# Routed experts: all sixteen on every token, or the two chosen ones on sorted rows

**Profiler page.** One profiled execution on the slowest core, in us unless ns is written; L12 is line 12 of the kernel. 1 busy time (PEld: TensorE's weight loads), 2 busy tenths in 40 slices (PEclk: granted clock), 3 DMA queues, 4 the chain that ended last, 5 costly groups with the idle time before them and its releaser, 6 DMA issues. The chain is left out here.

```text
span 2575.9 us, 37506 instructions
## 1 busy us (share of the span) xinstructions
PE 2189.8 (85%) x13232; PEld 1656.1 (64%) x13232; DVE 1439.2 (56%) x3315; ACT 1161.8 (45%) x3028; POOL 948.6 (37%) x721
## 2 busy tenths in 40 slices
PE   6899999999986977777447875778999997999997
PEld 5687887888764763222245653447887875677775
DVE  3345444444454249999765555437899897422223
ACT  3565565565565237655533003215666666111112
POOL 4535234333301215666210001024555552555552
PEclk8999999999998988998767887779999998999999
DMA  2101001010004000000001000150000000322221
GB/s 86 42 17 41 26 17 42 25 42 17 17 1 145 25 6 1 0 1 0 7 17 50 3 3 19 71 197 1 1 2 1 1 1 1 125 88 86 86 86 58
DMA packets 20334, 93.66 MB, mean 36 GB/s; under 512 B 3314, under 2 KB 4338, under 8 KB 15778
## 3 DMA queue, kind: packets, MB, share of 16 engines
q1 hardware_dynamic: 20148, 91.26, 10.1%
HBM read 89.15 MB, written 2.10 MB: 35 GB/s over the span
## 5 line engine op out<-in xcount | busy, mean ns | idle before, releaser
L741 DVE TENSOR_TENSOR gqa_out_t_lo<-bank,gqa_out_t_hi 128x256 fp32r<-128x256 f32 x128 | 54.3, 425 | 306.6 <-ACT gqa_out_t_hi L643 306.6
L1114 PE MATMUL bank<-ssm_read_out,ident 128*128 128x512 f32 x256 | 155.4, 701 | 65.5 <-POOL ssm_read_out L1212 54.8
L1212 POOL TENSOR_TENSOR ssm_read_out<-ssm_state,ssm_c_row 128x512 f32<-128x512 f32 x128 | 167.4, 1308 | 94.6 <-DVE ssm_state L1313 91.0
L2474 POOL TENSOR_TENSOR moe_w_lo<-moe_weights,moe_w_hi 128x1536 fp32r<-128x1536 f32 x40 | 139.9, 3498 | 104.0 <-DVE moe_w_hi L2608 104.0
L629 ACT ACTIVATE gqa_scores<-gqa_scores,gqa_denominators 128x128 f32<-128x128 f32 (+1 forms) x256 | 102.7, 448 | 148.0 <-DVE gqa_denominators L733 148.0
L259 PE MATMUL bank<-ident,norm_normed 128*128 128x128 f32 x256 | 57.3, 412 | 120.3 <-ACT norm_normed L234 120.1
L400 POOL TENSOR_TENSOR gqa_q_sq<-gqa_q_t 128x512 f32<-128x512 f32 x64 | 66.7, 1042 | 249.0 <-ACT gqa_q_t L598 246.2
L1313 DVE TENSOR_TENSOR_SCAN ssm_state<-ssm_decay,bank 128x512 f32<-128x512 f32 x128 | 155.3, 1214 | 2.2 <-ACT ssm_decay L1196 1.6
L2315 POOL TENSOR_TENSOR mla_queries_t<-mla_queries_t,mla_rotated 64x256 f32<-64x256 f32 x128 | 92.8, 725 | 167.0 <-DVE mla_rotated L2360 167.0
L1114 PEld LDWEIGHTS bank<-ssm_read_out,ident 128*128 128x128 f32 x256 | 45.2, 208 | 139.3 <-POOL ssm_read_out L1212 114.5
L259 PEld LDWEIGHTS bank<-ident,norm_normed 128*128 128x128 f32 x256 | 50.2, 219 | 127.7 <-ACT norm_normed L234 117.6
(11 more groups left out here) (396 smaller groups left out, 6947.1 us busy)
## 6 DMA issues: line engine op xcount, KB each, us to landing
moe_weights<-in_w SPq DMA_DIRECT2D x40, 768.0 KB, 4.2
gqa_weights<-in_Wqkv SPq DMA_DIRECT2D x8, 1536.0 KB, 6.6
gqa_weights<-in_Wo SPq DMA_DIRECT2D x8, 1024.0 KB, 5.0
mla_w_out<-in_w_out SPq DMA_DIRECT2D x4, 1024.0 KB, 6.8
branch<-in_w_out SPq DMA_DIRECT2D x4, 1024.0 KB, 10.5
mix_w_qkv<-in_Wqkv SPq DMA_DIRECT2D x3, 1024.0 KB, 4.9
mla_w_q_up_t<-in_w_q_up_nope_t SPq DMA_DIRECT2D x2, 1536.0 KB, 8.4
ffn_down_int<-in_down SPq DMA_DIRECT2D x11, 256.0 KB, 2.7
```

The lines of the kernel that those rows point to most:

```text
L1114: nc.tensor.matmul(bank[Y + i][:], ident[:], hc[:, u % READS, :], start=(n == 0), stop=(n == STATES - 1)).then_inc(S["y_mm"], 1)
L1212: nc.gpsimd.tensor_tensor(hc[:, u % READS, :], hs[:, u % SCANS, :], c_row[:, (u // 2) % CS, :], ALU.mult).then_inc(S["read"], 1)
L2474: nc.gpsimd.tensor_tensor(w_lo[:, n % RING], stage[:, n % STAGE], w_hi[:, n % RING].bitcast(FP32), ALU.subtract).then_inc(S["w_lo"], 1)
```

**Starting point.**

| | before |
|---|---|
| median time of 3 runs | 2569.76 us (2569.53 to 2572.79) |
| profiled execution | 2577.68 us, its span 2575.9 us |
| granted PE clock, mean | 0.923 of full speed |
| PE busy over the span | 2189.8 us (85%), 13232 matmuls |
| PEld busy | 1656.1 us (64%) |
| DVE, ACT, POOL busy | 1439.2, 1161.8, 948.6 us |
| read from HBM, written | 89.15 MB, 2.10 MB |

**Task.**

```python
gu_s = x2 @ shared_w_gate_up.T                      # shared: 512 -> 2 * 512 -> 512
g_s, u_s = jnp.split(gu_s, 2, axis=-1)
shared_out = jax.nn.silu(g_s) * u_s @ shared_w_down.T
logits = x2 @ gate_w.T                              # 16 experts
probs = jax.nn.softmax(logits, axis=-1)
topk_vals, topk_idx = jax.lax.top_k(probs, 2)
topk_vals = topk_vals / jnp.sum(topk_vals, axis=-1, keepdims=True)
combine = jnp.sum(jax.nn.one_hot(topk_idx, 16, dtype=x2.dtype) * topk_vals[..., None], axis=1)
gu = jnp.einsum('th,eih->eti', x2, w_gate_up)       # per expert 512 -> 2 * 128
g, u = jnp.split(gu, 2, axis=-1)
act = jax.nn.silu(g) * u
out_e = jnp.einsum('eti,ehi->eth', act, w_down)     # 128 -> 512
moe_out = jnp.einsum('eth,te->th', out_e, combine)
result = moe_out + shared_out
```

**Change tried.** The first half of the new `moe_ffn` computes the shared part as before, 4 units for each half of the tokens. Meanwhile DVE picks each token's two experts, a few small matmuls count the tokens ahead of it that chose the same expert, and every (token, choice) gets a slot; the slots of an expert begin at a multiple of 128. 31 tiles of 128 slots hold any distribution of 2048 choices over 16 experts. POOL sends the normalised token rows to their slots in DRAM by 16 indirect DMAs. The second half takes the tiles in turn: it loads 128 rows, turns them on PE, applies the expert of the tile and stores the results. The expert's number is read from SBUF into a register of PE, which addresses the gate and up weights (all experts are in SBUF), and into one of SP, which loads the down weights. The matmuls of the tiles are plain float32, not split. At the end 16 indirect DMAs take each token's two result rows back, and DVE adds them to the shared part with their gates. The slots in DRAM are zeroed during the fifth layer, weights are loaded ahead during the norm, and all norms write their normalised rows into `branch` instead of a tensor of their own.

The removed lines of the old `moe_ffn` are those printed above and are left out here, as are parts of the new one that are the old one's code for the shared units.

```diff
+SLOT_TILES = 31
...
+        self.by_slot, self.results = (nc.dram_tensor("moe_" + n, (SLOT_TILES * P, C), FP32, kind="Internal").ap()
+                                      for n in ("by_slot", "results"))
+        self.rows_zeroed = self.sem("rows_zeroed")
...
-        tmp = sb("normed", [P, NT, C])
+        tmp = chip.branch
...
+            sp.wait_ge(S["zero"], 1)
+            for s in range(SLOT_TILES):
+                sp.dma_start(chip.by_slot[s * P:(s + 1) * P, :], zero[:]).then_inc(chip.rows_zeroed, 16)
+            sp.wait_ge(chip.rows_zeroed, 16 * SLOT_TILES)
...
+def moe_ffn_early(chip, scope):
+    experts = sb("experts", [P, E, GU])
...
+    def sync(sp):
+        sp.dma_start(gw[:], d["gate_w7"]).then_inc(S["in"], 16)
+        for n in range(2):
+            sp.dma_start(stage[:, n], d["w7"][n]).then_inc(S[f"w{n}"], 16)
+        sp.dma_start(before[:], d["earlier7"]).then_inc(S["consts"], 16)
+        sp.dma_start(steps[:], d["steps7"]).then_inc(S["consts"], 16)
+        for n in range(2, SC):
+            sp.wait_ge(S["w_lo"], n - 1)
+            sp.dma_start(stage[:, n % 2], d["w7"][n]).then_inc(S[f"w{n}"], 16)
+        for e in range(E):
+            sp.dma_start(experts[:, e], d["w7"][SC + e][:, 0:GU]).then_inc(S["experts"], 16)
+    def split(pool, n):
+        pool.wait_ge(S[f"w{n}"], 16)
+        w = stage[:, n % 2]
+        nc.gpsimd.tensor_copy(w_hi[:, n], w).then_inc(S["w_hi"], 1)
+        pool.wait_ge(S["w_hi"], n + 1)
+        nc.gpsimd.tensor_tensor(w_lo[:, n], w, w_hi[:, n].bitcast(FP32), ALU.subtract).then_inc(S["w_lo"], 1)
+    def gpsimd(pool):
+        for n in range(2):
+            split(pool, n)
...
-def moe_ffn(chip):
+def moe_ffn(chip, early):
...
+                def send(t):
+                    for k in range(2):
+                        nc.gpsimd.indirect_dma_start(
+                            out=by_slot, out_offset=bass.IndirectOffsetOnAxis(ap=rows[:, 2 * t + k:2 * t + k + 1], axis=0),
+                            in_=branch[:, t, :], in_offset=None).then_inc(S[f"sent{2 * t // NT}"], 16)
+                for n in range(2, U):
+                    split(pool, n)
+                hidden_low(0)
+                pool.wait_ge(chip.rows_zeroed, 16 * SLOT_TILES)
+                pool.wait_ge(S["placed"], 1)
+                for n in range(1, UNITS):
+                    send(n - 1)
+                    if n == UNITS - 1:
+                        send(n)
+                    hidden_low(n)
...
+                def ranks():
+                    pe.wait_ge(S["picked"], 1)
+                    pe.wait_ge(S["consts"], 32)
+                    nc.tensor.matmul(bank[7][:, 0:(NT + 1) * E], before[:], both[:].rearrange("p t e -> p (t e)"),
+                                     start=True, stop=False)
                     for t in range(NT):
+                        later = bank[7][:, (t + 1) * E:(NT + 1) * E].rearrange("p (t e) -> p t e", e=E)
+                        ins = nc.tensor.matmul(later, ones[:], both[:, t:t + 1, :].to_broadcast([P, NT - t, E]),
+                                               start=False, stop=(t == NT - 1))
+                    ins.then_inc(S["rank"], 1)
+                def down(n):
+                    pe.wait_ge(S["h_lo"], n + 1)
                     for j in range(4):
+                        if n == 0 and j == 3:
+                            pe.wait_ge(S["ranked"], 1)
+                        if n == U:
+                            pe.wait_ge(S["y"], j + 1)
+                        a = (slice(0, P), n % 2, slice(j * P, (j + 1) * P))
+                        ins = split_matmul(nc, bank[4 + j][:], (h_hi[a], h_lo[a]),
+                                           (w_hi[:, n % U, GU:], w_lo[:, n % U, GU:]), n % U == 0, n % U == U - 1)
+                        if n % U == U - 1:
+                            ins.then_inc(S["y_mm"], 1)
+                    if n % U < U - 1:
+                        ins.then_inc(S["down"], 1)
+                    else:
+                        pe.wait_ge(S["y_mm"], 4 * (n // U + 1))
+                        pe.sem_inc(S["down"], 1)
+                gate_up(0)
+                for n in range(1, UNITS + 1):
+                    if n < UNITS:
+                        gate_up(n)
+                    if n == 1:
+                        ranks()
+                    down(n - 1)
...
+                    if n == U or n == UNITS:
+                        half = n // U - 1
+                        act.wait_ge(S[f"sent{half}"], 16 * NT)
+                        for j in range(4):
+                            act.wait_ge(S["y_mm"], 4 * half + j + 1)
+                            nc.scalar.activation(branch[:, 4 * half + j, :], bank[4 + j][:], ACT.Copy).then_inc(
+                                S["y"], 1)
...
+                tt(both[:, 0:NT, :], r1, r2, ALU.add).then_inc(S["picked"], 1)
+                chain(tt(ix[:], t1, t2, ALU.add))
+                chain(nc.vector.reciprocal(ix[:], ix[:]))
+                chain(tt(t1, t1, ix[:], ALU.mult))
+                chain(tt(t2, t2, ix[:], ALU.mult))
+                hidden(0)
+                total, held, upto = load[:, 0, :], load[:, 1, :], load[:, 2, :]
+                spare = p.rearrange("p t e -> p (t e)").rearrange("p (e c) -> p e c", c=8)
+                dve.wait_ge(S["rank"], 1)
+                chain(nc.vector.tensor_copy(total, bank[7][:, NT * E:(NT + 1) * E]))
+                chain(tt(spare, total.unsqueeze(2).to_broadcast([P, E, 8]),
+                         counts.unsqueeze(1).to_broadcast([P, E, 8]), ALU.is_gt))
+                chain(red(held, spare, AX, ALU.add))
+                dve.wait_ge(S["gw"], 4)
+                chain(nc.vector.tensor_tensor_scan(upto, load[:, 3, :], held, 0.0, ALU.mult, ALU.add))
+                chain(tt(held, upto, held, ALU.subtract))
+                place = p
+                stt(out=place, in0=held.unsqueeze(1).to_broadcast([P, NT, E]), scalar=float(P),
+                    in1=bank[7][:, 0:NT * E].rearrange("p (t e) -> p t e", e=E), op0=ALU.mult,
+                    op1=ALU.add).then_inc(S["ranked"], 1)
+                dve.wait_ge(S["ranked"], 1)
+                chain(tt(r1, r1, place, ALU.mult))
+                chain(tt(r2, r2, place, ALU.mult))
+                slot = both[:].rearrange("p t e -> p (t e)")[:, 0:2 * NT].rearrange("p (t k) -> p t k", k=2)
+                chain(red(slot[:, :, 0], r1, AX, ALU.add))
+                chain(red(slot[:, :, 1], r2, AX, ALU.add))
+                nc.vector.tensor_copy(rows[:].rearrange("p (t k) -> p t k", k=2), slot).then_inc(S["placed"], 1)
+                for n in range(1, 3):
+                    hidden(n)
+                passed = big[:].rearrange("p a t e -> p (a t e)")[:, 0:SLOT_TILES * E].rearrange("p (s e) -> p s e", e=E)
+                chain(tt(passed, upto.unsqueeze(1).to_broadcast([P, SLOT_TILES, E]),
+                         tiles.unsqueeze(2).to_broadcast([P, SLOT_TILES, E]), ALU.is_le))
+                first = both[:].rearrange("p t e -> p (t e)")[:, 0:SLOT_TILES]
+                dve.wait_ge(S["placed"], 1)
+                chain(red(first, passed, AX, ALU.add))
+                chain(nc.vector.tensor_scalar(first, first, float(E - 1), None, ALU.min))
+                nc.vector.tensor_copy(at[:], first).then_inc(S["at"], 1)
+                for n in range(3, UNITS):
+                    hidden(n)
+        shared.close()
...
+            @block.sync
+            def _(sp):
+                def load(s):
+                    if s >= IN:
+                        sp.wait_ge(T["x_tr"], s - IN + 1)
+                    sp.dma_start(xr[:, s % IN, :], by_slot[s * P:(s + 1) * P, :]).then_inc(T[f"x{s % IN}"], 16)
+                def load_down(s):
+                    if s >= IN:
+                        sp.wait_ge(T["y_mm"], s - IN + 1)
+                    e = sp.value_load(at[0:1, s:s + 1], min_val=0, max_val=E - 1)
+                    sp.dma_start(wd[:, s % IN, :], d["down7"][bass.DynSlice(e * P, P), :]).then_inc(T[f"d{s % IN}"], 16)
+                def store(s):
+                    sp.wait_ge(T["y"], s + 1)
+                    sp.dma_start(results[s * P:(s + 1) * P, :], y[:, s % OUT, :]).then_inc(T[f"stored{s % OUT}"], 16)
+                sp.wait_ge(S["at"], 1)
+                sp.wait_ge(S["sent0"], 16 * NT)
+                sp.wait_ge(S["sent1"], 16 * NT)
+                for s in range(2):
+                    load(s)
+                for s in range(SLOT_TILES + IN):
+                    if s + 2 < SLOT_TILES:
+                        load(s + 2)
+                    if s < SLOT_TILES:
+                        load_down(s)
+                    if s >= IN:
+                        store(s - IN)
+            @block.tensor
+            def _(pe):
+                def turn_rows(s):
+                    pe.wait_ge(T[f"x{s % IN}"], 16 * (s // IN + 1))
+                    if s >= 2:
+                        pe.wait_ge(T["x_t"], s - 1)
+                    for k in range(KC):
```

(254 more changed lines are left out.)

140 lines of the change are left out of this document (139 added, 1 removed).

**Estimate beforehand.** PE was taken to bound the expert layer; 2570 - 289 (units) + 121 (tiles) + 8 (change) + 32 (end) + 10 (routing, ranks) - 3 (preloaded weights) = 2449 us, range 2405 to 2500 us.

**Effect.** Faster: a run takes 5.8% less time than it did.

The changed kernel takes 2422.52 us (median of 4 runs, 2419.34 to 2423.07) where the kernel before takes 2571.28 us on the same chip (4 runs, 2569.53 to 2573.32): 148.8 us less, ratio 0.9419, 95% interval 0.9402 to 0.9435. The forecast was 2449 us, with 2405 to 2500 us as the range. The profiled execution of after has a span of 2417.4 us. The profiled execution of before, at 2577.68 us, lies 6.4 us above the median of its runs, so that the two traces differ by 158.5 us.

The account below looks back on a forecast made before the run.

Parts of the forecast that it names:

- The tiles: 31 expert tiles in series with the shared part: 3.2 us of PE work each, 3.9 us with the register read, 121 us.
- the forecast that the DMA supplies a tile in less time than PE needs: Three 256 KB transfers a tile; 768 KB land in 4.2 us, 256 KB in 2.7 us, so the DMA sustains a tile.
- The way in which the prediction thought the kernel could become slower: Reads, loads and handoffs not overlapped, PE clock halved: 8.5 us a tile, 264 us for 31, 2592 us; slower 0.03.
- 0.7 us a tile for the read of the expert's number: Reading the expert's number into a register holds up PE once a tile; 0.7 us allowed, priced by no row.
- Change to the tiles: Between shared part and tiles: last scatter, first load and first trip through the pipeline add about 8 us.
- The end: After the tiles: last store lands in 2.7 us, then 16 indirect gathers at some 1.8 us each on POOL's queue, 29 us.
- The wait for the routing chain: In the shared part, down one unit behind instead of three: PE waits for DVE, plus rank matmuls, about 10 us.
- The weights loaded ahead: Preloaded weights give about 3 us back where PE is half busy at clock 0.70.
- Zeroing and expert loads: They fall where the DMA is mostly idle and cost nothing.
- the removal: 32 of the 40 units go: 1216 matmuls on PE's path at 0.238 us, 289 us less.

**Why the prediction held, and which of its steps failed.**

**The main cause.** The kernel is 148.8 us faster because PE, which had no free time in this layer, no longer runs the 32 expert units. Taking those units alone out of the kernel before gave 2284.4 us, 290.8 us less; the prediction had 1216 matmuls at 0.238 us, 289 us. What replaces them costs 137 us (2421.5 us with a constant for each tile's expert, less 2284.4 us): an eighth of the expert work, 2048 chosen pairs of token and expert in place of 16384, but still 47% of the time. That is where the rest of the gain went.

An eighth of 290.8 us would be 36 us; the 31 tiles alone take 97 us. They have 3968 slots for the 2048 pairs, and a slot is dearer than a token was: 3.14 us for 128 slots are 24.5 ns each, where 38 matmuls at 0.238 us for 512 tokens were 17.7 ns. The tiles are turned on PE, and their matmuls are plain float32 instead of three split products. The other 40 us are the change to the tiles, the end of the layer and a longer norm ahead of it.

**The tiles: the mechanism was right, the size too large.** The prediction took the matmul times from the distances of the seventh layer's plain float32 matmuls and came to 3.2 us a tile, and added 0.7 us for a register read (below); the trace shows 3.14 us in all. That PE sets this pitch was tested: with half of the gate and up matmuls left out the kernel took 2401.0 us, 20.5 us less than with constants, and only then did PE wait for the transfers, at a DMA share of 0.93 and a pitch of 2.6 us. With all matmuls the share is 0.82 and PE has no gap, so the forecast that the DMA supplies a tile in less time than PE needs held, with little to spare. Its ground was thin: the 4.2 us in which one transfer of 768 KB landed before are longer than a tile, and what counts is that the transfers of several tiles overlap. The way in which the prediction thought the kernel could become slower, handoffs and loads that do not overlap and a tile of 8.5 us, did not come about: PE has no gap in the tiles, at a granted clock of 1.00.

**The step that failed: 0.7 us a tile for the read of the expert's number.** It was an allowance that no row supported, and the tiles do not have it: with constants in place of the reads the kernel took 2421.5 us (ratio 0.9403, 0.9386 to 0.942), with them 2422.5 us (0.9419, 0.9402 to 0.9435), and the pitch is 3.14 us in both traces. The intervals leave room for a few microseconds, not for 22. This accounts for 22 us of the 26.5 us by which the forecast was too high. How long a read takes, and what hides it, was not measured; that the pitch does not grow by it is shown.

**Change to the tiles.** The prediction had 8 us for the last scatter, the first load and the filling of the pipeline. From the last shared matmul to the last tile's copy out of PSUM it is 103.9 us, of which 31 tiles are 97 us: 7 us. In 3.55 us of them PE waits for the first rows.

**The end.** The prediction had 2.7 us for the last store and 29 us for the gathers, 32 us. The trace has 2.9 us and 27.4 us. POOL issues a gather every 1.24 to 1.67 us, and DVE, with two sums and the statistics for each 128 tokens, waits 0.2 to 0.6 us for most pairs: the two keep almost the same pace. The 1.8 us that the prediction gave a gather came from no row and was a little too much. With gathers and sums left out the kernel took 2398.3 us, 23 us less than with constants; from the last tile's copy to the last norm it is then 7.4 us instead of 31.0 us, most of it the statistics of the branch, which the gathers hide.

**The wait for the routing chain: mis-sized.** The prediction had 10 us, for PE waiting on DVE's choice of the experts and for the small matmuls of the ranks. The 8 shared units with the ranks take 70.4 us, against 288 matmuls at 0.238 us, 68.5 us, and the rank matmuls by themselves fill 2.0 us, so that next to no wait is left. DVE's operations of the chain take 0.16 to 0.29 us each, and the choice of experts ends 6 us after the turned logits are there, while PE is busy with the first two units.

**The weights loaded ahead: wrong sign.** The prediction counted 3 us back. Logits started 1.3 us later in the trace of after than in that of before, though the norm ahead began 4.9 us earlier: that norm took 26.4 us instead of 20.7. In it POOL now splits weights, and DVE's sums of the stream are held up meanwhile, as the first lines below, of after, show; the line behind them is such a sum in the trace of before.

```profile
2175.62 3.76 POOL L2460 TENSOR_TENSOR moe_shared_lo<-moe_shared_in,moe_shared_hi 128x1536 fp32r<-128x1536 f32 x1
2176.01 0.68 DVE L184 BATCH_NORM_STATS2 norm_stats<-stream 128x6 f32<-128x512 f32 x1
...
2176.62 3.32 DVE L197 TENSOR_TENSOR stream<-stream,branch 128x512 f32<-128x512 f32 x1
```

```profile
2178.47 0.67 DVE L193 TENSOR_TENSOR stream<-stream,norm_normed 128x512 f32<-128x512 f32 x1
```

The sum takes 0.67 us in before; here it ends at 2179.94 us, 0.56 us after POOL's operation. The Trainium skill, SBUF — State Buffer, section "Who interferes with whom", states that a DVE tensor_tensor with both inputs in SBUF contends with GpSimd's reads, and that the one that comes second is blocked until the first has finished. The trace agrees: the sum is held until POOL's operation ends, and the statistics, with one input, take their usual 0.68 us beside the same operation.

Four DVE steps of this norm are longer than in before, all while POOL works: by 0.7 us, 1.1 us, 1.3 us (two sums) and 2.65 us, together the 5.7 us. The norm takes 20.7 us in the two traces without the weights loaded ahead and 26.4 us in that of after and of the kernel with constants. No kernel with the weights loaded ahead left out POOL's splitting, so that the cause rests on these traces. A split of the gate weights just ahead of the logits was held up in the same way, 1.40 us instead of 0.23 us.

**Zeroing and expert loads.** They were forecast to cost nothing. With the zeroing, four traces reach the norm ahead of the layer at 2162.9 to 2169.7 us; without it, two reach it at 2164.2 and 2167.8 us. So it costs nothing that this scatter shows, though the DMA share reaches 0.99 between 1380 and 1400 us. The expert loads bring the share to 0.99 between 2180 and 2200 us; no run left them out.

The terms together: too much by 22 us for the reads, 2 for the tiles' matmuls, 1 for the change to the tiles, 8 for the routing wait, 4 at the end (32 us against 30.3, less 2.2 of last statistics that are gone) and 2 at the removal; too little by 10 us for the norm and the start of the layer. That is 29 us net, where the measured median lies 26.5 us under the forecast. That the forecast is no farther off is in part luck: the 10 us of the other sign offset a quarter of what was too much. The terms also mix medians and single traces. Between the two traces alone, which differ by 158.5 us and not by 148.8, the units give 3.5 us more, and 4.9 us lie ahead of the layer.

**What to carry to other kernels.**

When the busy engine has no gap, count its instructions that go and multiply by their distance in a full stretch; this gave 289 us for 290.8 measured. What replaces them must be priced by stage in the same way, here 31 tiles at the pitch of PE's own matmuls, then what stands in series behind (27 us of gather with PE idle), and a ratio of arithmetic says little: an eighth of the work took 47% of the time, as nearly half of the 3968 slots are empty, a slot costs PE 24.5 ns where a token cost 17.7 ns, and the ends of the phases overlap with nothing. By these traces, work that is moved to POOL to get it out of the way belongs where DVE does not add two SBUF operands.

**What the runs showed of the hardware that was not expected.**

A register read from SBUF on PE in every tile, with the operands of four matmuls addressed by it, left the pitch of 3.14 us as it was. A DVE sum of two SBUF tensors took 3.32 us instead of 0.67 us beside one POOL operation of 3.76 us. Two gathers of 128 rows of 2 KB were sustained in about 2.7 us, with the DMA share at 0.67 and POOL busy for 1.0 us of each.
